# Moving the split of the edge attributes from the slot tables to the second neighbour sum of a graph network kernel

**Profile.** One profiled execution on the slowest core, in us unless ns is written; L12 is line 12 of the kernel. 1 busy time (PEld: TensorE's weight loads), 2 busy tenths in 40 slices (PEclk: granted clock), 3 DMA queues, 4 the chain that ended last, 5 costly groups with the idle time before them and its releaser, 6 DMA issues. The chain is left out here.

```text
span 6712.5 us, 116095 instructions
## 1 busy us (share of the span) xinstructions
PE 4809.3 (72%) x23510; PEld 3539.0 (53%) x23511; DVE 3513.1 (52%) x8354; ACT 1748.0 (26%) x4826; POOL 2312.9 (34%) x1849
## 2 busy tenths in 40 slices
PE   3588799666666659835995299477787777877775
PEld 1233499633333344434884145366666666666664
DVE  4566533377777740051221400676666776666675
ACT  2233211145444400111221001233322333223331
POOL 1000000255555200012000200388845888188870
PEclk9855699877777779977997599798898888988887
DMA  2222333455555303106995231254434555245441
GB/s 97 99 83 84 94 117 117 138 147 127 134 134 136 83 31 136 83 6 187 262 260 166 64 135 78 78 118 117 117 88 107 118 119 119 75 117 119 116 114 57
DMA packets 693923, 768.11 MB, mean 114 GB/s; under 512 B 402774, under 2 KB 559154, under 8 KB 690607
## 3 DMA queue, kind: packets, MB, share of 16 engines
q1 hardware_dynamic: 413805, 469.70, 23.0%
q0 software_dynamic: 276800, 293.32, 17.8%
q10 hardware_dynamic: 3130, 3.20, 0.1%
HBM read 625.48 MB, written 138.39 MB: 114 GB/s over the span
## 5 line engine op out<-in xcount | busy, mean ns | idle before, releaser
L2022 POOL DMA_INDIRECT rel_got<-x_table,tile_src x1275 | 1598.6, 1254 | 1184.0 <-POOLq L2377 537.5
L2084 PE MATMUL banks<-rel_hot,rel_msg 125*128 125x150 f32 x5880 | 1216.7, 336 | 320.4 <-ACT rel_msg L2056 319.0
L2084 PEld LDWEIGHTS banks<-rel_hot,rel_msg 125*128 125x128 f32 x5880 | 976.9, 222 | 418.5 <-DVE acc L2112 308.3
L826 POOL DMA_INDIRECT kv_rows<-kv_table,kv_idx x450 | 546.3, 1214 | 1439.4 <-issue 1120.9
L2056 ACT ACTIVATE rel_msg<-rel_prod 125x256 f32<-125x256 f32 x1470 | 612.0, 417 | 1403.1 <-DVE rel_prod L2125 1370.9
L2112 DVE TENSOR_TENSOR acc<-acc,banks 128x300 f32 x1470 | 684.4, 466 | 247.3 <-PE banks L2084 232.3
L2125 DVE TENSOR_TENSOR rel_prod<-rel_got,banks 125x256 f32<-125x256 f32 x1470 | 607.5, 414 | 370.8 <-issue 195.2
L2069 PE MATMUL banks<-ew_parts,rel_attr 99*125 99x256 bf16 x1470 | 469.6, 319 | 305.1 <-DMA rel_attr<-attr_parts 302.5
L1351 PE MATMUL banks<-sum_adj,nodes 125*128 125x500 f32 (+1 forms) x1400 | 560.6, 561 | 166.4 <-DMA sum_adj<-adj 166.3
L1351 PEld LDWEIGHTS banks<-sum_adj,nodes 125*128 125x128 f32 x1400 | 253.7, 194 | 473.7 <-issue 291.7
L957 ACT ACTIVATE nodes<-kv_rows,nodes 125x64 f32<-125x64 f32 x1800 | 454.0, 334 | 119.2 <-PE banks L887 118.0
(11 more groups left out here) (384 smaller groups left out, 6690.1 us busy)
## 6 DMA issues: line engine op xcount, KB each, us to landing
w<-in_w SPq DMA_DIRECT2D x226, 512.0 KB
sum_adj<-adj SPq DMA_DIRECT2D x24, 3173.8 KB
rel_attr<-attr_parts SPq DMA_DIRECT2D x1470, 46.9 KB, 2.9
kv_table<-stage SPq DMA_DIRECT2D x25, 2000.0 KB
adj<-adj_stage SPq DMA_DIRECT2D x125, 317.4 KB
rel_got<-x_table,tile_src POOLq DMA_INDIRECT x1275, 4.2
attr_parts<-nodes SPq DMA_DIRECT2D x10, 1992.2 KB
xr<-row_table SPq DMA_DIRECT2D x113, 125.0 KB
```

The source lines that it names most:

```text
L826: pool.indirect_dma_start(kv[:, s % KVRING, :], None, c.kv_table, bass.IndirectOffsetOnAxis(c.kv_idx[:, s:s + 1], 0))\
L2022: pool.indirect_dma_start(got[:, t % TRING, :], None, table, bass.IndirectOffsetOnAxis(c.tile_src[:, t:t + 1], 0))\
L2084: mm = pe.matmul(c.ps[6 + r % 2][:, k * COLS:(k + 1) * COLS], msg[:, r % BUFS, k * 128:(k + 1) * 128], hot[:, r, :], start=True, stop=True)
```

**Starting point.**

| part | start us | end us | length us |
|---|---|---|---|
| profiled execution, own time | | | 6714.59 |
| its span | 0 | 6712.5 | 6712.5 |
| slot tables, with the split (to VectorE's last copy) | 3.1 | 275.5 | 272.4 |
| second neighbour sum (first load issued, to the last copy of ScalarE) | 3818.7 | 4142.4 | 323.7 |

**Computes.**

```python
# layer 2 (layer 1 has a neighbour sum of the same form)
agg = segment_sum(x[src], dst, num_segments=N)
h = (x + agg) @ W.T + b                      # then batch norm
# layer 3, three times; ew is the same in each
ew = edge_attr @ edge_w + edge_b             # (53125, 32) @ (32, 256)
msg = relu(x[src] * ew)
```

**Modification.** The split leaves `slot_tables` (its loads, stores, steps of VectorE, ScalarE and GpSimd, and the call `split_next()` at five places of each turn's sequence) and moves into the second call of `dense_sum`. There it has 40 pieces of 85 partitions x 500 values and three buffers. Its loads and stores are issued from ScalarE's queue; ScalarE takes six steps of it ahead of each chunk's copy-out. The arithmetic and the bytes are the same; a contiguous run of the transfers is 2,000 bytes where it was 8,000.

```diff
 def slot_tables(nc, c):
-    AG, AH, AB = 5, 2, 2
-    T, K = EDGE_TILES // AG, ATTRS // AH
-    pieces = [(g, h) for g in range(AG) for h in range(AH)]
...
             @block.vector
             def _(v):
                 do = Chain(v, dve)
-                pieces_left = iter(range(len(pieces) + 1))
-
-                def split_next():
...
                     v.sem_inc(ask, 1)
-                    split_next()
                     v.wait_ge(mm_done, 2 * turn + 1)
...
-def dense_sum(nc, c, name, x, acc):
+def dense_sum(nc, c, name, x, acc, split=False):
 
     B = 3
+    AG, AH, AB = 5, 8, 3
+    T, K = EDGE_TILES // AG, ATTRS // AH
+    pieces = [(g, h) for g in range(AG) for h in range(AH)] if split else []
...
+        if split:
+            attr = ctx.enter_context(nc.sbuf_tensor("attr_in", [T, AB, K, P], F32))
+            parts = ctx.enter_context(nc.sbuf_tensor("attr_split", [T, AB, PARTS, K, 2, P], BF16))
...
             @block.scalar
             def _(a):
-                for k, (w, n) in enumerate(chunks):
+                def fetch(n):
+                    g, h = pieces[n]
+                    a.dma_start(attr[:, n % AB], c.attrT[g * T:(g + 1) * T, h * K:(h + 1) * K, :]).then_inc(attr_in[n % AB], 16)
+
+                def store(n):
+                    g, h = pieces[n]
+                    for copy in (low, high_copy, by_pool, mid_copy):
+                        a.wait_ge(copy, n + 1)
+                    a.dma_start(c.attr_parts[g * T:(g + 1) * T].rearrange("j (q k) b e -> j q (k b e)", q=PARTS)
+                                [:, :, h * K * 2 * P:(h + 1) * K * 2 * P],
+                                parts[:, n % AB].rearrange("j q k b e -> j q (k b e)")).then_inc(attr_out[n % AB], 16)
+
+                def first_parts(n):
+                    b = n % AB
+                    a.wait_ge(attr_in[b], 16 * (n // AB + 1))
+                    if n >= AB:
+                        a.wait_ge(attr_out[b], 16 * (n // AB))
+                    a.copy(parts[:, b, 0, :, 0, :], attr[:, b]).then_inc(high, 1)
+                    a.wait_ge(high, n + 1)
+                    a.copy(parts[:, b, 1, :, 0, :], parts[:, b, 0, :, 0, :]).then_inc(high_copy, 1)
+
+                def next_parts(n):
+                    b = n % AB
+                    a.wait_ge(rest, n + 1)
+                    a.copy(parts[:, b, 0, :, 1, :], attr[:, b]).then_inc(mid, 1)
+                    a.wait_ge(mid, n + 1)
+                    a.copy(parts[:, b, 1, :, 1, :], parts[:, b, 0, :, 1, :]).then_inc(mid_copy, 1)
+
+                def keep(k):
+                    w, n = chunks[k]
                     a.wait_ge(used, 2 * k + 2)
                     for o in range(KC):
                         a.copy(acc[:, o, w * DWIN:(w + n) * DWIN], c.ps[k % 2 * KC + o][:, 0:n * DWIN]).then_inc(kept, 1)
+                if split:
+                    a.dma_start(ew[0:ATTRS, :], c.edge_w).then_inc(ew_load, 16)
+                    a.dma_start(ew[ATTRS:ATTRS + 1, :], c.edge_b).then_inc(ew_load, 16)
+                    for n in range(AB):
+                        fetch(n)
+                per = -(-(len(pieces) + 2) // len(chunks))
+                for k in range(len(chunks)):
+                    for n in range(k * per, (k + 1) * per):
+                        if 2 <= n < len(pieces) + 2:
+                            store(n - 2)
+                            if n - 2 + AB < len(pieces):
+                                fetch(n - 2 + AB)
+                        if 1 <= n < len(pieces) + 1:
+                            next_parts(n - 1)
+                        if n < len(pieces):
+                            first_parts(n)
+                    keep(k)
...
+            if split:
+                @block.gpsimd
+                def _(pool):
+                    for n in range(len(pieces)):
+                        pool.wait_ge(high, n + 1)
+                        pool.tensor_copy(parts[:, n % AB, 2, :, 0, :], parts[:, n % AB, 0, :, 0, :]).then_inc(by_pool, 1)
+
+                @block.vector
+                def _(v):
...
+                    for n in range(len(pieces) + 1):
+                        if n >= 1:
+                            b = (n - 1) % AB
+                            v.wait_ge(mid, n)
+                            v.tensor_tensor(parts[:, b, 2, :, 1, :], attr[:, b], parts[:, b, 0, :, 1, :], ALU.subtract)\
+                                .then_inc(low, 1)
+                        if n < len(pieces):
+                            b = n % AB
+                            v.wait_ge(high, n + 1)
+                            v.tensor_tensor(attr[:, b], attr[:, b], parts[:, b, 0, :, 0, :], ALU.subtract).then_inc(rest, 1)
...
-        dense_sum(nc, c, "sum2", c.nodes, acc)
+        dense_sum(nc, c, "sum2", c.nodes, acc, split=True)
```

More of the change, by code:

```diff
@@ L237, in slot_tables @@
         blank, ask, mm_done, picked = (c.sem(n) for n in ("neighbours_blank", "table_asked", "table_mm", "picked"))
[L238 to L246, removed]
         kinds = [(P, NODE_TILES, SLOTS, ["dst", "src", "t3", "t8", "before", "after"]),
@@ L279, in _ @@
                                  .rearrange("(p e) -> p e", e=P)).then_inc(load, 16)
[L281 to L325, removed]
@@ L331, in _ @@
                 pool.iota(border_i[:, :], [[1, DWINS]], base=0, channel_multiplier=0).then_inc(pool_done, 1)
-                for n in range(len(pieces)):
-                    pool.wait_ge(high, n + 1)
-                    pool.tensor_copy(parts[:, n % AB, 2, :, 0, :], parts[:, n % AB, 0, :, 0, :]).then_inc(by_pool, 1)
             @block.vector
@@ L1329, in dense_sum @@
         loaded = [c.sem(f"{name}_loaded{b}") for b in range(B)]
-        used, summed, kept = (c.sem(name + n) for n in ("_used", "_summed", "_kept"))
+        used, kept = (c.sem(name + n) for n in ("_used", "_kept"))
+        if split:
+            attr = ctx.enter_context(nc.sbuf_tensor("attr_in", [T, AB, K, P], F32))
+            parts = ctx.enter_context(nc.sbuf_tensor("attr_split", [T, AB, PARTS, K, 2, P], BF16))
+            ew = ctx.enter_context(nc.sbuf_tensor("edge_w_in", [ATTRS + 1, D], F32))
+            ew_split = ctx.enter_context(nc.sbuf_tensor("edge_w_split", [ATTRS + 1, PARTS, D], BF16))
+            attr_in = [c.sem(f"attr_loaded{b}") for b in range(AB)]
+            attr_out = [c.sem(f"attr_stored{b}") for b in range(AB)]
+            ew_load, ew_chain, ew_done, ew_put, high, rest, mid, low, high_copy, by_pool, mid_copy = (
+                c.sem(n) for n in ("edge_w_loads", "edge_w_chain", "edge_w_done", "edge_w_put", "attr_high", "attr_rest",
+                                   "attr_mid", "attr_low", "attr_high_copy", "attr_high_by_pool", "attr_mid_copy"))
         with nc.Block() as block:
@@ new lines, in _ @@
+                if split:
+                    a.wait_ge(ew_done, 1)
+                    for row, b, part in ((0, 0, 0), (1, 0, 1), (2, 0, 2), (0, 1, 0), (1, 1, 1), (2, 1, 0)):
+                        a.dma_start(c.ew_parts[row * ATTRS:(row + 1) * ATTRS, b, :], ew_split[0:ATTRS, part, :])\
+                            .then_inc(ew_put, 16)
+                    for q in range(PARTS):
+                        row = PARTS * ATTRS + q
+                        a.dma_start(c.ew_parts[row:row + 1, 0, :], ew_split[ATTRS:ATTRS + 1, q, :]).then_inc(ew_put, 16)
+                    a.wait_ge(ew_put, 16 * (2 * PARTS + PARTS))
+                    for b in range(AB):
+                        a.wait_ge(attr_out[b], 16 * len(pieces[b::AB]))
@@ new lines, in dense_sum @@
+            if split:
+                @block.gpsimd
[5 more added lines that the diff above has]
+                def _(v):
+                    put = Chain(v, ew_chain)
+                    v.wait_ge(ew_load, 32)
+                    put(v.tensor_copy(ew_split[:, 0, :], ew[:, :]))
+                    put(v.tensor_tensor(ew[:, :], ew[:, :], ew_split[:, 0, :], ALU.subtract))
+                    put(v.tensor_copy(ew_split[:, 1, :], ew[:, :]))
+                    put(v.tensor_tensor(ew_split[:, 2, :], ew[:, :], ew_split[:, 1, :], ALU.subtract))
+                    v.sem_inc(ew_done, 1)
+                    for n in range(len(pieces) + 1):
[8 more added lines that the diff above has]
+                            v.tensor_tensor(attr[:, b], attr[:, b], parts[:, b, 0, :, 0, :], ALU.subtract).then_inc(rest, 1)
```

**Estimate beforehand.** Five DMA engines, shared by both queues, were taken to bound the second sum: 6697 - 111 (slot tables) + 245 (split in the sum) = 6831 us, slower, 8 in 10 between 6745 and 6900.

**Effect.** Run time went up by 1.6%.

The changed kernel took 6805.59 us (median of 4 runs, 6796.94 to 6808.98), the kernel before 6699.45 us over the 4 runs now at hand: a ratio of 1.0158, 95% interval 1.014 to 1.0175. It is slower by 106 us; its time was predicted as 6831 us.

The account below looks back on a forecast made before the run.

Parts of the forecast that it names:

- both queues share the five engines: Second sum: transfers of 125 or 85 partitions use only five DMA engines, the same five from SyncE's and ScalarE's queues.
- the contrary: Second sum: other DMA engines serve ScalarE's queue, leaving a 15 us tail, 6601 us; faster by over 0.2% had chance 0.18.
- What the slot tables gave back: Slot tables: without VectorE's 150.9 us of split steps and waits, less about 40 us, they end some 111 us earlier.
- waits for TensorE that would stay: Slot tables: behind each turn's picks, TensorE's table matmuls would still hold VectorE about 40 us over the three turns.
- What the split cost in its new place: Second sum: the split's added 27.2 MB lengthen a stage of 324 us by 245 us, taken between 200 and 270.
- the rate of the experts' weights: Second sum: their 17.5 GB/s an engine suggested about 20 for 2,000-byte runs, 100 GB/s in all, a 270 us split.
- no idle time to hide in: Second sum: the transfer stream is nearly full, so the split at 136 GB/s adds 200 us without idle DMA time.
- The waits behind ScalarE: Second sum: TensorE waits while ScalarE's split steps delay copy-outs; the same time seen from another engine, no separate size.

**Why the prediction was right, and where its sizes were off.**

**The main cause.** The second sum's matrix loads already filled the DMA engines that they run on, and the split's transfers run on the same ones. Before, while TensorE worked, the stage moved its bytes at a DMA share of 0.32 of sixteen engines, five of sixteen, at 136 GB/s (0.29 and 126 GB/s over the whole stage); with the split beside it the share was 0.32, the rate 127 GB/s, and the stage grew from 324.0 to 535.5 us. The cause was shown by spreading: when the split's 85 partitions were cut into 80 and 5 and the matrix's 125 into 112 and 13, the share rose to 0.90 with 239 GB/s (over 50 us of the stage), and the same work took 330.6 us in that stage and the kernel 6597.8 us in place of 6805.6.

By the Trainium skill, "DMA: Bandwidth & Descriptors", section "Why a DMA increments its semaphore by 16 and not by 1", a transfer runs on the largest k up to 16 that divides the slowest dimension of both its sides, and from the two hardware queues on the lowest-numbered k. This case agrees: 125 partitions alone showed 0.32, 85 alone 0.31 in the old place, both queues together 0.32, and the spread kernel 0.90.

**Using ScalarE's queue gave no second road.** The prediction took it that both queues share the five engines, and named the contrary as the strongest way to a faster kernel, with 6601 us. The queues did share them. The time for the contrary came out close, 6597.8 us once the spreading had made engines free, but from other terms. Against the profile before, the second sum then began 121.0 us earlier and lasted 6.6 us longer, 114 us in all, where 96 us had been taken off 6697 us. That the totals meet within 4 us is partly luck.

**What the slot tables gave back.** Predicted 111 us, measured 118.5 us at their end and 117.2 us at the start of the second sum. The prediction took VectorE's 44.8 us of split steps and 106.1 us of waits for them, less 40 us of waits for TensorE that would stay. These new waits for TensorE were larger, 48.7 us (20.3 before, 69.0 after). What made up for them is a term that the prediction left out: the tables' own steps on VectorE took 68.6 us in place of 79.4, as GpSimd no longer copied pieces of the split beside them. The edge weights' steps (1.4 us) and some small waits (about 3 us) went too. So the two errors cancel in part, and the closeness of 111 to 118.5 is in part luck.

**What the split cost in its new place.** Predicted 245 us, measured 211.5 us; this is the term that was most mis-sized. It was taken between 200 us (27.2 MB at 136 GB/s) and 270 us, the latter from the rate of the experts' weights, 17.5 GB/s an engine, which I had raised to 20. The split's packets of 2,000 bytes moved 22.6 GB/s an engine (27.34 MB in 14.1% of 16 engines over 537 us), so they needed 242 us of the five. And the prediction left no idle time to hide in, where the matrix's packets had held the five engines for 303 us of the 324 (29.2% of sixteen): 21 us were free. After, 546 us of packets passed in 535.5 us, an overlap of 10 us. 242 - 21 - 10 is the measured 211. The experts' rate of 17.5 GB/s an engine did not carry over to packets of 2,000 bytes.

**How near the total came.** Both misses lie the same way. Between the profiled executions the kernel lost 90.5 us, where 134 had been added; the medians differ by 106 us, as the profiled execution of the kernel before was 15 us above its median. So 25 us is the miss of the total (6831 against 6805.6 us), and some 43 us that of the terms.

**The waits behind ScalarE were a symptom, as predicted.** TensorE waited 162.4 us for copy-outs that stood behind split steps and split transfers in ScalarE's stream. With four PSUM slots for the chunks in place of two, these waits fell to 77.5 us and the kernel still took 6805.9 us; with all of the split's arithmetic left out and only its transfers kept, 6805.8 us. TensorE's falling clock (0.50 while it waited, 0.76 on average) cost little too: its matmuls were busy 283.5 us after and 281.1 before.

**What the shares of bytes don't tell.** Cutting only the split's transfers into 80 and 5 partitions gave back 81 us, and cutting only the matrix's into 112 and 13 gave 107 us, where 146 and 186 were expected from the bytes left on the five engines. The step that failed there is that the five engines share by bytes. They share by packets: over 118 us of the changed kernel the matrix passed 586 packets (14.72 MB) and the split 587 (1.15 MB). A piece of the split is 340 packets (85 partitions, one run of 2,000 bytes loaded and three stored); at five packets a microsecond that is an estimate of 68 us a piece, and pieces began 70 and 54 us apart then. Cut into 80 and 5, if each part spreads evenly, a piece keeps 24 packets on each of the five engines, an estimate of 24 us at one turn a microsecond; it took 28 us while the matrix was in flight and 5 us when not. That it isn't the copy-out order was shown by adding four PSUM slots: the pieces still came each 28 us, and the kernel took 6747.9 us. Why the matrix's cut alone gave 107 us was not followed up.

The Trainium skill, page "DMA: Bandwidth & Descriptors", section "Queues, rings and completion order", says that each DMA engine takes turns between the queues packet by packet; the 586 packets beside 587 agree with that.

**What to carry to other kernels.**

Before work is moved "beside" a stage, read the stage's DMA share together with its partition counts: with 125 and 85 partitions on five engines, 0.31 is full. A second queue added no engines here; cutting each transfer into a part of partitions that sixteen divides and a rest did (112 + 13, 80 + 5), and both streams had to be cut. Where two streams do meet on the same engines, compare their packets as well as their bytes: the one with short packets is held back while the other is in flight. A long wait of TensorE for ScalarE is not the cause until a run without it is faster: here halving it changed nothing.

**What the runs showed of the hardware that was not expected.**

- A transfer instruction can hold its engine: while matrix packets passed, loads issued by ScalarE lasted 49.03, 48.53 and 42.31 us, where most others of the same 166 KB took 0.55 to 1.26 us, and ScalarE did no copy-out meanwhile. With the split over sixteen engines two such issues took 0.82 us together, also while the matrix was in flight.
- Two streams on the same five engines don't share by bytes but packet for packet: with the matrix in flight the split passed 587 packets beside 586 and so moved 1.15 MB in 118 us, 10 GB/s of the 135. ScalarE began split pieces of 664 KB 70 and 54 us apart then (3763.62, 3833.66 and 3887.91 us), and about 5.8 us apart, 117 GB/s, when the matrix's three buffers were full. The stage's length is the sum of both all the same.
- Packets of 2,000 bytes cost little here: 22.6 GB/s an engine against 26.7 for the matrix's (40.63 MB in 17.7%).
- VectorE's steps ran longer beside a copy of GpSimd: one took 1.92 us while GpSimd copied a piece of the split, and 0.38 us with GpSimd idle. In all, moving the split away took 10.8 us off the tables' own VectorE steps.
